# Pair 11 meets fields 4 to 19 as half embeddings, and two groups of products are added by accumulating DMAs

### What does this kernel compute?

```python
e = jnp.stack([tbl_0[ids[:, 0]], ..., tbl_31[ids[:, 31]]], axis=1)      # 512 x 32 x 64
row, col = np.triu_indices(32, k=1)
z = jnp.einsum('bni,oni,bno->bn', e[:, row], kernel, e[:, col])         # 512 x 496
h = jnp.concatenate([z, dense_ctx], axis=1)
h = jnp.maximum(h @ W_top1 + b_top1, 0.0)
h = jnp.maximum(h @ W_top2 + b_top2, 0.0)
y = h @ W_top3
```

### Which lines change?

Couples of pair 11 with the pairs 2 to 9 become eight couples of half embeddings (two groups of four, 60 to 67 in the list), in the place of eight that met a pair's full embeddings. Their two additions of 128 x 2048 numbers are made by two accumulating DMAs, which GpSimd issues behind the gathers 97 and 101; VectorE and TensorE wait for each of these DMAs' own semaphore. These two groups are summed 14 couples after their last product. GpSimd's own additions stay 26.

```diff
--- before.py
+++ after.py
@@ -49,6 +49,8 @@
 
 PAIR, MIXED, QUAD = range(3)
 QUAD_FROM = 12
+
+EARLY_QUADS = range(1, (QUAD_FROM - 1) // 2)
 QUADS = PAIRS // 2 - 1
 CHUNK_ROWS = 32
 COUPLES = []
@@ -73,16 +75,19 @@
 
 _plain = []
 for _q in range(QUAD_FROM):
-    _pairs = [(_q, PAIR, _p, None) for _p in range(_q - _q % 2)]
+    _pairs = [(_q, PAIR, _p, None) for _p in range(_q - _q % 2) if _q + 1 < QUAD_FROM or _p // 2 not in EARLY_QUADS]
     _plain += _pairs[:-1] + _mixed(_q) + _pairs[-1:]
-for _q in range(QUAD_FROM, PAIRS, 2):
+for _q in range(QUAD_FROM - 2, PAIRS, 2):
     while len(_plain) > 1:
         _group(_plain[:2], 2)
         _plain = _plain[2:]
     _quads = [(_k, _n) for _k in (_q, _q + 1) for _n in range(_q // 2)]
+    if _q < QUAD_FROM:
+        _quads = [(_q + 1, _n) for _n in EARLY_QUADS]
     for _i in range(0, len(_quads), 2):
         _group([(_k, QUAD, _n, _half) for _half in range(2) for _k, _n in _quads[_i:_i + 2]], 4)
-    _plain += _mixed(_q) + _mixed(_q + 1)
+    if _q >= QUAD_FROM:
+        _plain += _mixed(_q) + _mixed(_q + 1)
 for _i in range(0, len(_plain), 2):
     _group(_plain[_i:_i + 2], 2)
 NC = len(COUPLES)
@@ -123,12 +128,23 @@
 
 
 
-LAG, QUAD_LAG, BURST = 3, 10, 2
+LAG, QUAD_LAG, DMA_LAG, BURST = 3, 10, 14, 2
+
+
+ADD_BEHIND = [97, 101]
+BY_DMA = len(ADD_BEHIND)
+
+
+def lag(g):
+
+    return DMA_LAG if g in QUAD_GROUPS[:BY_DMA] else QUAD_LAG if g in QUAD_GROUPS else LAG
+
+
 BURST_AFTER = {}
 _next = 0
 for _k in range(NC):
     _ready = _next
-    while _ready < NG and ends(_ready) + (QUAD_LAG if GROUPS[_ready][1] else LAG) <= _k + 1:
+    while _ready < NG and ends(_ready) + lag(_ready) <= _k + 1:
         _ready += 1
     _ready = min([_ready] + [g for g in range(_next + 1, NG) if GROUPS[g][2] != GROUPS[_next][2]])
     if _ready - _next >= (1 if GROUPS[_next][1] else BURST) or _ready > _next and _ready < NG and (
@@ -271,6 +287,7 @@
         t_done = sem("t_done")
         prod_done = sem("prod_done")
         added = sem("added")
+        added_by_dma = [sem(f"added_by_dma_{d}") for d in range(BY_DMA)]
         summed = sem("summed")
         z_done = sem("z_done")
         h1_ready, h1_act = sem("h1_ready"), [sem(f"h1_act_{m}") for m in range(HID1 // P)]
@@ -286,7 +303,10 @@
                 engine.dma_start(table[part, j], rows_of[part]).then_inc(table_arrived[j // 2], 16)
 
         def wait_for_addition(engine, d):
-            engine.wait_ge(added, 2 * (d + 1))
+            if d < BY_DMA:
+                engine.wait_ge(added_by_dma[d], 16)
+            else:
+                engine.wait_ge(added, 2 * (d - BY_DMA + 1))
 
         @block.sync
         def _(sp):
@@ -338,6 +358,14 @@
         @block.gpsimd
         def _(pool):
             pool.wait_ge(ids_arrived, 16)
+
+            def add_by_dma(d):
+                first = GROUPS[QUAD_GROUPS[d]][0]
+                to, of = home(first), home(first + 2)
+                pool.wait_ge(prod_done, first + 4)
+                pool.dma_start(prod[:, to:to + 2, :], half[:, of:of + 2, :], accum_op=ALU.add).then_inc(
+                    added_by_dma[d], 16)
+
             for i, f in enumerate(GATHERED_FIELDS):
                 for t in range(NB):
                     at = i * NB + t
@@ -345,7 +373,9 @@
                         out=rows[:, i // 2, t, EMBED * (i % 2):EMBED * (i % 2 + 1)], out_offset=None,
                         in_=tables[f], in_offset=bass.IndirectOffsetOnAxis(ap=idx[:, at:at + 1], axis=0),
                     ).then_inc(rows_arrived[i // 2], 16)
-            for g in QUAD_GROUPS:
+                    if at in ADD_BEHIND:
+                        add_by_dma(ADD_BEHIND.index(at))
+            for g in QUAD_GROUPS[BY_DMA:]:
                 for i in range(2):
                     first = GROUPS[g][0] + i
                     to, of = prod[:, home(first), :], half[:, home(first + 2), :]
```

### What did one profiled run look like?

One profiled execution on the slowest core, in us unless ns is written; L12 is line 12 of the kernel. 1 busy time (PEld: TensorE's weight loads), 2 busy tenths in 40 slices (PEclk: granted clock), 3 DMA queues, 4 the chain that ended last, 5 costly groups with the idle time before them and its releaser, 6 DMA issues.

```text
span 226.2 us, 2833 instructions
## 1 busy us (share of the span) xinstructions
PE 220.4 (97%) x1100; PEld 78.9 (35%) x1100; DVE 167.9 (74%) x179; ACT 39.9 (18%) x66; POOL 161.4 (71%) x134
## 2 busy tenths in 40 slices
PE   5999999999989999999999999999999999999996
PEld 2333333343333333333333333333333333333441
DVE  2679939777857888888888878999898999920112
ACT  2501532151051042100500110501005100004110
POOL 3777777777777777777777778999999999900000
DMA  5971114543335153414163753243030100000000
GB/s 136 264 236 28 26 35 127 152 129 73 111 81 157 28 135 105 121 28 117 28 171 70 265 166 101 59 129 93 0 96 0 46 0 3 0 0 0 0 0 0
DMA packets 10453, 18.75 MB, mean 83 GB/s; under 512 B 3773, under 2 KB 3901, under 8 KB 10312
## 3 DMA queue, kind: packets, MB, share of 16 engines
q1 hardware_dynamic: 6804, 14.65, 21.6%
q0 software_dynamic: 3328, 3.41, 7.9%
q10 hardware_dynamic: 308, 0.51, 0.7%
HBM read 14.90 MB, written 0.00 MB: 66 GB/s over the span
## 4 chain that ended last, share of the span: by engine, by line
PE 96%; DMA 1%; DVE 1%; ACT 1%; issue 0%; SPq 0%
PE t_ps L544 51%; PE z_ps L504 20%; PE tr_ps L490 7%; PE t_ps L559 5%; PE tr_ps L479 3%; PE t_ps L581 3%; PE z_ps L490 3%; PE tr_ps L559 2%; PE t_ps L528 1%; DMA prod<-ids_in_rows 1%; ACT e_pair L368 1%; PE z_ps L589 0%; PE tr_ps L589 0%; DVE spread L428 0%; DVE ids_float L426 0%
## 5 line engine op out<-in xcount | busy, mean ns | idle before, releaser
L344 POOL DMA_INDIRECT rows<-table,idx x104 | 100.6, 968 | 34.8 <-issue 31.4
L544 PE MATMUL t_ps<-e_pair,k_sb 64*128 64x512 f32 x496 | 117.3, 606 | 0.9 <-ACT e_pair L368 0.7
L457 DVE TENSOR_TENSOR prod<-t_ps,e_pair 128x1024 f32<-128x1024 f32 x72 | 83.4, 1217 | 23.8 <-PE t_ps L544 20.7
L544 PEld LDWEIGHTS t_ps<-e_pair,k_sb 64*128 64x128 f32 x496 | 43.8, 186 | 70.9 <-issue 39.7
L353 POOL TENSOR_TENSOR prod<-prod,half 128x1024 f32<-128x1024 f32 x26 | 60.6, 2367 | 2.0 <-DVE half L457 2.0
L504 PE MATMUL z_ps<-prod,const 128*32 128x512 f32 x392 | 48.1, 599 | 0.0
L457 DVE TENSOR_TENSOR half<-t_ps,e_quad 128x1024 f32<-128x1024 f32 x26 | 30.7, 1219 | 2.4 <-PE t_ps L544 2.3
L457 DVE TENSOR_TENSOR prod<-t_ps,e_quad 128x1024 f32<-128x1024 f32 x26 | 30.5, 1214 | 0.0
L368 ACT COPY e_pair<-tr_ps 128x512 f32<-128x512 f32 x14 | 8.2, 587 | 125.5 <-PE tr_ps L479 112.5
L421 DVE TENSOR_SCALAR e_quad<-prod,row_numbers 125x512 f32<-125x512 f32 x48 | 20.7, 495 | 4.6 <-PE tr_ps L490 2.4
L504 PEld LDWEIGHTS z_ps<-prod,const 128*32 128x32 f32 x392 | 9.8, 109 | 29.8 <-issue 23.3
(11 more groups left out here) (31 smaller groups left out, 34.8 us busy)
## 6 DMA issues: line engine op xcount, KB each, us to landing
k_sb<-kernel_t SPq DMA_DIRECT2D x15, 512.0 KB, 3.6
e_quad<-e_pair SPq DMA_DIRECT2D x56, 64.0 KB, 2.0
rows<-table,idx POOLq DMA_INDIRECT x104, 2.7
w_sb<-w SPq DMA_DIRECT2D x1, 1024.0 KB
half<-table SPq DMA_DIRECT2D x4, 224.0 KB
w_sb<-w SPq DMA_DIRECT2D x1, 512.0 KB
half<-table ACTq DMA_DIRECT2D x2, 224.0 KB
k_sb<-kernel_t SPq DMA_DIRECT2D x1, 256.0 KB, 2.6
```

The source lines that it names most:

```text
L344: nc.gpsimd.indirect_dma_start(out=rows[:, i // 2, t, EMBED * (i % 2):EMBED * (i % 2 + 1)], out_offset=None, in_=tables[f], in_offset=bass ...
L457: nc.vector.tensor_tensor(ring[:, home(k)].rearrange("p (n b) -> p n b", n=2), t_ps[:, k % T_RING], meets, ALU.mult).then_inc(prod_done, 1)
L544: last = nc.tensor.matmul(t_ps[:, k % T_RING, bank, :], k_sb[side, k % (K_RING * K_GROUP), :], e_pair[side, pair, :], start=True, stop=True)
```

### What were the times without the change?

| | |
|---|---|
| median of 3 runs | 226.87 us (226.74 to 227.62) |
| profiled execution's own time | 228.16 us |
| its span in the trace | 226.2 us |
| TensorE busy | 220.4 us (97%) |
| VectorE busy | 167.9 us (74%) |
| GpSimd busy | 161.4 us (71%) |
| granted clock of TensorE | 1.00 |
| chain that ended last | TensorE 96% |

### What did the forecast say?

TensorE and VectorE were taken to alternate as the limit; couples 63 to 82 at VectorE's pace, 22.0 us plus 0.7 us of bubbles, make 22.7 against 24.19 us, a 1.5 us gain: 225.4 us, range 224.5 to 228.5.

### What happened to the run time?

Slower: a run takes 1.4% more time than it did.

The changed kernel takes 230.41 us (median; 229.7 to 231.78), the kernel before 227.36 us beside it: ratio 1.0139, 95% interval 1.011 to 1.0168. It is slower by 1.4%. The profiled execution's own time is 230.41 us, its span 228.6 us; before they were 228.16 and 226.2 us.

The account below looks back on a forecast made before the run.

Parts of the forecast that it names:

- The gain from two sums fewer and later ones: TensorE from couple 63 to 82: eight sum matmuls out, two sums moved to couples 77 and 81; 1.5 us gained.
- its own pace: VectorE's products from couple 63 to 82: 1.16 us a couple, 22.0 us for 19 couples.
- the sum allowed 0.7: Couples 63 to 82: 22.0 us of VectorE's products plus an estimated 0.7 us of bubbles gives 22.7 us.
- the slack: Second addition pair's end to its sum on TensorE: 5.5 us before, 2.4 + 1.5 go, about 1.5 us stay.
- 1 MB is 7.2 us at that ratio, which fits: Accumulating DMAs: priced from 512 KB landing in 3.6 us, each lands before VectorE wants its place.
- a rival: At couples 74 and 78: DMAs taking 12 us and queueing cost VectorE 4 us or more; slower had 0.26.
- the main line: Couples 63 to 82 take 22.7 against 24.19 us, the DMAs fit, nothing behind couple 82 changes pace; 225.4 us.
- The strongest way to the other side: VectorE's second halves at couples 74 and 78 wait for 12 us DMAs, losing 4 us or more: 229.5 us; slower 0.26.
- Wanted at about 138 and 143 us: When VectorE's second halves at couples 74 and 78 need the places read by DMAs issued at about 128.5 and 134.5 us.
- this case: Slow DMAs hold up VectorE at couples 74 and 78, 229.5 us; slower had chance 0.26.
- the stretch: TensorE's time from the start of couple 63 to the start of couple 82: 24.19 us before, 22.7 us forecast.

### Why was the prediction wrong?

The kernel took 230.41 us in place of 227.36 (ratio 1.0139); the forecast was 225.4 us, made from a median before of 226.87, with the range ending at 228.5. The main cause is that VectorE's second halves of couples 74 and 78 waited 1.14 and 2.58 us for the two accumulating DMAs, because the ring for second halves holds three groups and the third group behind writes into what the DMA still reads. The DMAs landed 10.6 and 11.6 us after their issue. With a ring of four groups (and ten places for products) those waits were gone and the kernel took 227.12 us, ratio 0.9997; with the additions left out it took 226.39 us, ratio 0.9962.

- **The gain from two sums fewer and later ones: 1.5 us forecast, 0.93 us measured.** Direction and place were right. From couple 63 to 82 TensorE needs 24.19 us before and 23.26 us with the additions left out, where 22.7 was forecast. VectorE did not run through at its own pace: it was idle for 1.57 us, where the sum allowed 0.7. It waited for TensorE each time: 0.22 us behind transposes, 0.48 us behind transposes and a sum, and 0.87 us behind the burst of two groups.
- **GpSimd's two issues move its additions to about 138.4 us and the slack holds: right.** They started at 138.34 us, an issue took 1.01 us, and nobody lost time by it: from couple 82 to VectorE's last four products the kernel before, the changed one and the one without the two additions (where GpSimd's own start at 135.80 us) all take 46.61 us.
- **"1 MB is 7.2 us at that ratio, which fits": the step that failed.** It took the landing of a plain load of weights, 3.6 us for 512 KB, as the price, and left the two additions' own size to a rival. A plain copy of the same tiles did land after 5.7 and 7.1 us, without a wait of VectorE and at ratio 0.9976. The addition took 10.6 and 11.6 us, and 8.0 and 9.0 us where neither the dense weights nor another addition was ahead of it (the second one alone, and the first one with the dense weights loaded earlier). In packet time of the 16 engines the copy costs 2.8 us and the addition 5.1 us. The Trainium skill, page "Collectives: The Full Stack", section "The bandwidth ceiling: the fold count and why AG ≠ RS ≠ AR", says of the reduce-scatter, whose addition is made in the DMA engines, that "the add needs two source reads" and that it so moves at about half the rate of the all-gather's plain copy. This case's factor of 1.8, for a kernel's own accumulating DMA, is near it.
- **What else was in the DMA engines was left out of the main line.** It took the two DMAs as if nothing ran ahead of them. A lone second addition had its first packet 1.6 us after its issue and landed after 8.0 us, just in time. In the changed kernel the first packets came 3.9 and 4.5 us after the issues: the first addition was issued 3 us behind 1.5 MB of dense weights, the second stood behind the first and the load of 512 KB beside it. With the dense weights moved 24 us ahead both landed after 9.0 us, the first wait was gone, the second was 1.68 us and the ratio 1.0046. The DMA engines' share was 0.97 to 1.04 from 128 to 146 us. The large transfers took the engines one after another there, the weights up to 133.18 us, the first addition from 132.34 to 138.47, a weight load from 137.46 to 140.00, the second addition from 139.12 us. That each goes whole fits the Trainium skill, page "DMA: Bandwidth & Descriptors", section "Queues, rings and completion order", by which an engine takes packets from its queues in turn and finishes one, typically some 9 to 17 descriptors, before it switches. An addition has 8 of the trace's 8 KB pieces on each engine; that they are one such packet is not shown by these runs.
- **The strongest way to the other side was the one that came.** It named the ring, couples 74 and 78, the two streams of an addition, the queueing of one DMA behind the other, and 229.5 us should they take 12 us; they took up to 11.6 us and the time was 230.41. "Wanted at about 138 and 143 us" was right too: without the additions VectorE comes to them at 137.3 and 142.3 us by the trace. What it lacked was the dense weights ahead of the first DMA. And the forecast gave this case 0.26 and ended its range at 228.5, below the 229.5 us that it had itself worked out for it.

In the profiles the stretch explains 2.36 us of a span 2.4 us longer: 3.29 us that the DMAs cost, less the 0.93 us gained. The medians differ by 3.05 us. The execution profiled before was 0.8 us longer than its median, so the traces show a smaller difference; in what part of the kernel the medians differ more stays open.

### What carries over to other kernels?

Before a DMA takes over an engine's work, find the next writer of the buffer that it reads as well as the next reader of what it writes: here the reader was put 14 couples behind, but the writer came 11 couples behind the last product of the group and was the one that waited. In this case an accumulating DMA took 1.8 times the engine time of a copy of the same bytes, so price it by that and not by a plain load, and add what is already in flight when it is issued: here transfers took the engines one after another. When the chain of waits suddenly runs through an engine that got no slower, look at where it leaves that engine, since that is the new wait.

### What did the runs show of the hardware?

- An accumulating DMA from SBUF to SBUF of 1 MB of 32-bit numbers landed after 8.0 us with one 512 KB load near it, after 9.0 us each when two were issued 6.2 us apart, and after 10.6 to 11.6 us when a 1.5 MB load was in flight as well. With that load in flight 512 KB landed after 4.8 and 6.9 us, and a copy of 1 MB after 5.7 and 7.1 us.
- The packets of such an addition took 5.0 to 5.9 us of all 16 DMA engines, those of the copy 2.6 to 3.0 us. The transfers held the engines one after another: a 512 KB load issued at 133.48 us had its first packet at 137.46 us, about a microsecond before the end of an addition that had begun at 132.34 us.
- To issue the addition kept GpSimd for 1.01 us at both sizes; to issue the copy kept it for 0.59 us.
